# Rebuilding the prologue of a split-precision attention kernel, with eight matmuls issued twice

**Profiler page.** How to read it: one execution, slowest core, us unless ns; L and a number is a source line. 1 busy time by engine, 2 the same in 40 slices (tenths; PEclk the granted TensorE clock), 3 DMA queues, 4 the chain that set the end, 5 groups by cost and what they waited for, 6 DMA issues and landing times.

```text
span 301.9 us, 4451 instructions; the slowest of 8 cores (297.3 to 301.9 us)
## 1 busy us (share of the span) xinstructions
PE 285.6 (95%) x1450; PEld 231.6 (77%) x1450; DVE 212.1 (70%) x423; ACT 199.5 (66%) x410; POOL 207.4 (69%) x217
## 2 busy tenths in 40 slices
PE   6669899999999999999999999999999999997995
PEld 4556487677887887788788878887888788676993
DVE  2974614977775878587858577675868799468782
ACT  3474489558558846994598469657955786664452
POOL 5538577446756966588679778956986998645463
PEclk9695799999999999999999999999999999999799
DMA  6530530000000000000000000300000000000000
GB/s 126 167 115 2 208 131 0 2 0 0 2 0 0 1 2 1 0 2 0 0 1 2 1 2 0 130 2 0 1 2 0 1 0 2 1 0 0 2 1 21
DMA packets 2406, 7.02 MB, mean 23 GB/s; under 512 B 525, under 2 KB 1230, under 8 KB 2254
## 3 DMA queue, kind: packets, MB, share of 16 engines
q1 hardware_dynamic: 1950, 6.60, 7.0%
q10 hardware_dynamic: 432, 0.13, 0.3%
HBM read 6.60 MB, written 0.13 MB: 22 GB/s over the span
## 4 chain that ended last, share of the span: by engine, by line
PE 84%; DVE 7%; ACT 4%; DMA 2%; issue 1%; POOL 1%; POOLq 0%; SPq 0%; DVEq 0%; ACTq 0%
PE score L1029 10%; PE score L1031 10%; PE score L1030 10%; PE o_ps L1029 9%; PE o_ps L1031 9%; PE o_ps L1030 9%; PE misc L1104 7%; PE misc L1166 2%; PE misc L1167 2%; DMA early<-in_ctx 2%; PE o_ps L1049 2%; PE misc L1105 1%; PE misc L1090 1%; DVE part_max L785 1%; PE misc L1091 1%
## 5 line engine op out<-in xcount | busy, mean ns | idle before, releaser
L500 POOL TENSOR_TENSOR p_lo<-p,p_hi 128x512 fp32r<-128x512 f32 (+1 forms) x118 | 155.0, 1323 | 56.2 <-ACT p_hi L582 47.6
L581 ACT ACTIVATE p<-score 128x512 f32<-128x512 f32 (+1 forms) x120 | 72.7, 606 | 62.7 <-PE score L1031 62.2
L785 DVE TENSOR_REDUCE part_max<-misc 128x1 f32<-128x464 f32 (+1 forms) x128 | 75.7, 632 | 20.9 <-PE misc L1104 19.0
L582 ACT ACTIVATE p_hi<-score 128x512 fp32r<-128x512 f32 (+1 forms) x120 | 72.3, 603 | 0.0
L1029 PE MATMUL score<-g_hi,keys_split 128*128 128x512 f32 (+1 forms) x120 | 47.7, 397 | 1.0 <-DVE g_hi L796 1.0
L1029 PE MATMUL o_ps<-p_hi,keys_split 128*128 128x512 f32 (+1 forms) x120 | 48.6, 405 | 0.0
L1031 PE MATMUL o_ps<-p_lo,keys_split 128*128 128x512 f32 (+1 forms) x120 | 47.4, 395 | 0.0
L1031 PE MATMUL score<-g_lo,keys_split 128*128 128x512 f32 (+1 forms) x120 | 47.3, 394 | 0.0
L1030 PE MATMUL o_ps<-p_hi,keys_split 128*128 128x512 f32 (+1 forms) x120 | 47.2, 393 | 0.0
L1030 PE MATMUL score<-g_hi,keys_split 128*128 128x512 f32 (+1 forms) x120 | 47.2, 393 | 0.0
L1104 PE MATMUL misc<-keys_split,g_hi 128*128 128x464 f32 x96 | 35.0, 421 | 1.0 <-issue 0.7
(11 more groups left out here) (210 smaller groups left out, 516.7 us busy)
## 6 DMA issues: line engine op xcount, KB each, us to landing
early<-in_units SPq DMA_DIRECT2D x2, 960.0 KB, 4.8
early<-in_units SPq DMA_DIRECT2D x1, 1536.0 KB, 7.4
early<-in_ctx SPq DMA_DIRECT2D x2, 384.0 KB, 6.1
early<-in_wv SPq DMA_DIRECT2D x1, 512.0 KB, 4.8
early<-in_wo_t SPq DMA_DIRECT2D x1, 512.0 KB, 7.4
early<-in_wk_t SPq DMA_DIRECT2D x1, 448.0 KB, 8.1
early<-in_wq_t SPq DMA_DIRECT2D x1, 448.0 KB, 8.7
x_in<-in_x SPq DMA_DIRECT2D x1, 128.0 KB, 2.8
```

What stands on the lines that cost most here:

```text
L500: nc.gpsimd.tensor_tensor(p_lo[0:k, n % RP, :], p32[0:k, n % R32, :], p_hi[0:k, n % RP, :].bitcast(F32), ALU.subtract).then_inc(lows_done, 1)
L581: nc.scalar.activation(p32[0:k, n % R32, :], score[0:k, n % SBANKS, :], ACT.Exp)
L582: nc.scalar.activation(p_hi[0:k, n % RP, :], score[0:k, n % SBANKS, :], ACT.Exp).then_inc(exps_done, 1)
L785: nc.vector.tensor_reduce(part_max[:, b, c:c + 1], misc[:, i, 0:width], AX.X, ALU.max).then_inc(emptied[i], 1)
```

**Old kernel.**

- median of 3 runs: 303.45 us (302.12 to 303.49)
- the profiled execution's own time: 303.64 us
- its span on the slowest core (core 6): 301.9 us (cores: 297.3 to 301.9 us)
- mean granted TensorE clock, cores: 0.966 to 0.986 of full speed
- busy: PE, DVE, ACT, POOL: 285.6, 212.1, 199.5, 207.4 us
- granted clock in the first 8 of 40 slices (7.5 us each), in tenths: 9 6 9 5 7 9 9 9
- PE's share of the chain that ended last: 84%

**Reference program.**

```python
x = x + xcond(ctx, layernorm(x), cond)      # x: 8 x 256 x 128, ctx: 8 x 1601 x 128
x = x + ffn(layernorm(x))

def xcond(ctx, latents, shift, scale):
    kv_x = layer_norm(ctx) * ln1_w + ln1_b
    lat = (layer_norm(latents) * ln2_w + ln2_b) * (1 + scale) + shift
    q = lat @ Wq.T                           # 16 heads of 64
    k, v = split(concat(kv_x, lat) @ Wkv.T)  # 1857 keys
    w = softmax(q k / sqrt(64))
    return (w v) @ Wo.T

def ffn(x):                                  # 16 experts of 128, top 2, and a shared part of 256
    gates = sigmoid(top_2(x @ router_w.T))
    moe = sum_e gate_e * down_e(silu(gate(x)) * up(x))
    return moe + shared_down(silu(shared_gate(x)) * shared_up(x))
```

**Patch.** All of it is in the prologue and in the first nine tiles of the main loop.

- The first pair's two key products go into one PSUM bank and are copied out together; a second copy of the folding matrix (`t1k`) serves them.
- The first maxima are cut at the 512-column chunks in which the transposed rows arrive, in the order 1, 0, 2, 3, instead of at 464 columns; the cut holds for the maxima of every pair, the order for the first. The call for the first maxima passes `times=2`; the matmul of chunks 1 and 2 is then issued twice with the same operands and result, that of chunks 0 and 3 once.
- The value weights are loaded and multiplied in two groups of four pairs, at other places between the maxima; their `m1` products are spread out.
- Rows are normalised in other groups, and GpSimd takes four of the tiles. VectorE takes the statistics of the second half of the rows after its first normalisation.
- The high part of the other query weights goes from VectorE to ScalarE, in two parts. On GpSimd the rest of their larger part and of two groups of rows moves behind the start of the main loop (tiles 2, 5 and 8).
- The idle matmuls (`run_idle`) change in number, and four stand round `shift(0)`.

```diff
-MAXW = COLS // 4 // 2 * 2
-MAXR = -(-(SC - 3 * MAXW) // 2) * 2
+MAXR = -(-(COLS - 3 * 512) // 2) * 2
+FIRST_CHUNKS = (1, 0, 2, 3)
+WQ_PARTS = [slice(P, 2 * P), slice(2 * P, PAIRS * P)]
+LATE_ROWS = {5: 2, 8: 3}
...
-WARM_LATENTS, WARM_KEYS, WARM_ROWS, WARM_WEIGHED = 9, 2, 4, 2
+WARM_LATENTS, WARM_KEYS, WARM_ROWS, WARM_SHIFT = 11, 4, 2, 2
...
-ACT_ROWS = [range(LATS, LATS + 3), range(KT - 3, KT)]
-DVE_ROWS = [range(LATS + 3, LATS + FULL // 2), range(LATS + FULL // 2, KT - 3)]
-VALUE_PARTS = H // 4
-FIRST_PIECE = 4
+ACT_ROWS = [(2, 3), (10, 11), (12, 13)]
+DVE_ROWS = (4, 5, 6)
+POOL_ROWS = [(7,), (8, 9), (14,)]
+VALUE_STEPS = [("vw", 0, 0), ("vw", 0, 1), ("m1", 0), ("m1", 1), ("vw", 1, 0), ("vw", 1, 1), ("m1", 2), ("m1", 3),
+               ("m2", 0), ("m2", 1), ("m2", 2), ("m2", 3)]
+VALUE_AT = {step: n + 1 for n, step in enumerate(VALUE_STEPS)}
...
-    return (j % 4, j // 4) if p == 0 else (j // 4, j % 4)
+    return (j % 4, FIRST_CHUNKS[j // 4]) if p == 0 else (j // 4, j % 4)
...
-            sp.dma_start(wv[:, :, :], a["wv"]).then_inc(value_in, 16)
-            sp.dma_start(wo_t[:, :, :], a["wo_t"]).then_inc(value_in, 16)
+            for g in range(2):
+                pairs = slice(4 * g, 4 * g + 4)
+                sp.dma_start(wv[:, pairs, :], a["wv"][:, pairs, :]).then_inc(value_in[g], 16)
+                sp.dma_start(wo_t[:, pairs, :], a["wo_t"][:, pairs, :]).then_inc(value_in[g], 16)
...
-            sp.wait_ge(value_copied, VALUE_PARTS)
-            sp.wait_ge(wq_split, 1)
+            sp.wait_ge(value_copied, VALUE_AT["vw", 1, 1])
+            sp.wait_ge(wq_split, 2)
...
-            for h, (lo, hi) in enumerate(CTX_HALVES):
+            pool.wait_ge(rows_ready, 1)
+            nc.gpsimd.tensor_copy(rows_in[:, 0:LATS, 1:D], normed2[:, :, 1:D]).then_inc(token_rows, 1)
+            def spread_of(h):
+                lo, hi = CTX_HALVES[h]
                 pool.wait_ge(var_done, 2 + h)
                 chain(nc.gpsimd.tensor_tensor(rstd[:, lo:hi], rstd[:, lo:hi], minus_half[:, lo:hi], ALU.pow))
                 nc.gpsimd.tensor_tensor(shrunk[:, lo:hi], shrunk[:, lo:hi], rstd[:, lo:hi], ALU.mult).then_inc(rstd_done, 1)
-                if h == 0:
-                    pool.wait_ge(rows_ready, 1)
-                    nc.gpsimd.tensor_copy(rows_in[:, 0:LATS, 1:D], normed2[:, :, 1:D]).then_inc(token_rows, 1)
+            def normalise(group):
+                for k in POOL_ROWS[group]:
+                    r = rows_of(k)
+                    ins = nc.gpsimd.tensor_scalar(rows_in[0:r, k, 1:D], rows_in[0:r, k, 1:D], mean[0:r, k:k + 1], rstd[0:r, k:k + 1],
+                                                  ALU.subtract, ALU.mult)
+                ins.then_inc(pool_rows, 1)
+            spread_of(0)
+            normalise(0)
...
             pool.sem_inc(lows_done, R32)
+            spread_of(1)
+            normalise(1)
+            normalise(2)
             for j in range(COL_CHUNKS):
                 pool.wait_ge(cols_copied, j + 1)
                 c = columns(j)
                 nc.gpsimd.tensor_tensor(cols_lo[:, c], cols_in[:, c], cols_hi[:, c].bitcast(F32), ALU.subtract).then_inc(cols_split, 1)
...
+                lo, hi = GROUPS[g]
                 pool.wait_ge(high_set, g + 1)
                 if hi == KT:
                     hi = KT - 1
                     nc.gpsimd.tensor_tensor(rows_lo[0:REST, hi, :], rows_in[0:REST, hi, :], rows_hi[0:REST, hi, :].bitcast(F32), ALU.subtract)
                 nc.gpsimd.tensor_tensor(rows_lo[:, lo:hi, :], rows_in[:, lo:hi, :], rows_hi[:, lo:hi, :].bitcast(F32),
                                         ALU.subtract).then_inc(rows_split, 1)
-                if g == 0:
-                    pool.wait_ge(others_wq_high, 1)
-                    nc.gpsimd.tensor_tensor(wq_lo[:, P:], wq_raw[:, P:], wq_hi[:, P:].bitcast(F32), ALU.subtract).then_inc(wq_split, 1)
+            queries_weight_low(0)
+            rows_low(0)
+            rows_low(1)
...
             for n in range(NT):
                 if n in LATE_LOWS:
                     continue
+                if n == 2:
+                    queries_weight_low(1)
+                if n in LATE_ROWS:
+                    rows_low(LATE_ROWS[n])
                 pool.wait_ge(exps_done, n + 1 + SBANKS)
                 pool.wait_ge(values_done, n + 1)
                 k = rows_of(tile_at(n % KT))
...
             act.wait_ge(vec_in, 16)
             act.wait_ge(consts_done, 1)
+            nc.scalar.activation(t1k[:], fold_base[:], ACT.Copy, scale=vec_t[:, 1:2]).then_inc(t1_done, 1)
             chain(nc.scalar.activation(t1[:], fold_base[:], ACT.Copy, scale=vec_t[:, 1:2]))
             nc.scalar.activation(t1[:, 0:1], vec_t[:, 2:3], ACT.Copy).then_inc(t1_done, 1)
             i, n = TURNS.turn(("lat",))
             act.wait_ge(affine_done, 1)
             act.wait_ge(filled[i], n)
             nc.scalar.activation(lat_hi[:], misc[:, i, 0:SX], ACT.Identity, scale=q_affine[:, 0:1], bias=q_affine[:, 1:2]).then_inc(lat_high, 1)
+            nc.scalar.activation(lat_t[:], misc[:, i, 0:SX], ACT.Identity, scale=q_affine[:, 0:1], bias=q_affine[:, 1:2]).then_inc(lat_turned, 1)
+            act.wait_ge(lat_turned, 1)
+            act.sem_inc(emptied[i], 1)
             act.wait_ge(first_wq_in, 16)
             nc.scalar.activation(twice(first_wq_hi), first_wq(), ACT.Copy).then_inc(wq_high, 1)
-            beside(("wk", 0, 0))
...
             queries_high(0)
+            columns_high(0)
+            columns_high(1)
+            weighed_high(0)
+            value_weights_out(("vw", 0, 0))
+            value_weights_out(("vw", 0, 1))
+            columns_copy(0)
+            columns_copy(1)
             act.wait_ge(rstd_done, 3)
             normalise(1)
-            for j in range(COL_CHUNKS):
-                c = columns(j)
-                act.wait_ge(turned_cols, j + 1)
-                nc.scalar.activation(cols_hi[:, c], turned_bank(j)[:, 0:c.stop - c.start], ACT.Copy).then_inc(cols_high, 1)
-                if j == 1:
-                    weighed_high(0)
-            for j in range(COL_CHUNKS):
-                c = columns(j)
-                nc.scalar.activation(cols_in[:, c], turned_bank(j)[:, 0:c.stop - c.start], ACT.Copy).then_inc(cols_copied, 1)
-            for j in range(2 * VALUE_PARTS):
-                value_weights_out(j)
-                if j % 2 == 1:
-                    lo, hi = GROUPS[j // 2]
-                    if hi == KT:
-                        hi = KT - 1
-                        nc.scalar.activation(rows_hi[0:REST, hi, :], rows_in[0:REST, hi, :], ACT.Copy)
-                    nc.scalar.activation(rows_hi[:, lo:hi, :], rows_in[:, lo:hi, :], ACT.Copy).then_inc(high_set, 1)
+            normalise(2)
+            value_weights_out(("m1", 0))
+            value_weights_out(("m1", 1))
+            columns_high(2)
+            columns_high(3)
+            value_weights_out(("vw", 1, 0))
+            value_weights_out(("vw", 1, 1))
+            columns_copy(2)
+            columns_copy(3)
+            queries_weight_high(0)
+            rows_high(0)
+            value_weights_out(("m1", 2))
+            rows_high(1)
+            rows_high(2)
+            rows_high(3)
+            value_weights_out(("m1", 3))
+            queries_weight_high(1)
             for n in range(LEAD):
                 exps(n)
...
                 i, n = TURNS.turn(("max", p, j))
                 dve.wait_ge(filled[i], n)
                 b, c = block_and_chunk(p, j)
-                width = MAXW if c < 3 else SX + MAXR
+                width = 512 if c < 3 else MAXR
                 nc.vector.tensor_reduce(part_max[:, b, c:c + 1], misc[:, i, 0:width], AX.X, ALU.max).then_inc(emptied[i], 1)
...
             ins.then_inc(rows_ready, 1)
-            for h, (lo, hi) in enumerate(CTX_HALVES):
+            def spread_of(h):
+                lo, hi = CTX_HALVES[h]
                 dve.wait_ge((rows_got, rest_got)[h], 16 * (h + 1))
                 row_stats(range(lo, hi))
+                nc.vector.memset(rows_in[:, lo:min(hi, KT - 1), 0:1], 1.0)
+                if hi == KT:
+                    nc.vector.memset(rows_in[0:REST, hi - 1, 0:1], 1.0)
                 nc.vector.tensor_scalar(shrunk[:, lo:hi], mean[:, lo:hi], -1.0, None, ALU.mult)
                 nc.vector.tensor_scalar(rstd[:, lo:hi], moments[:, lo:hi, 1], EPS, None, ALU.add).then_inc(var_done, 1)
-                if h == 0:
-                    nc.vector.memset(rows_in[:, lo:hi, 0:1], 1.0)
-                    i, n = TURNS.turn(("lat",))
-                    dve.wait_ge(lat_high, 1)
-                    nc.vector.tensor_scalar(lat_t[:], misc[:, i, 0:SX], q_affine[:, 0:1], q_affine[:, 1:2], ALU.mult, ALU.add).then_inc(emptied[i], 1)
-                    dve.wait_ge(wq_high, 1)
-                    nc.vector.tensor_tensor(twice(first_wq_lo), first_wq(), twice(first_wq_hi).bitcast(F32), ALU.subtract)
-                    dve.wait_ge(emptied[i], n + 1)
```

(204 more changed lines are left out.)

50 lines of the change are left out of this document (22 added, 28 removed).

**After the run.** Faster: a run takes 0.9% less time than it did.

The changed kernel took a median of 299.9 us in 9 runs (299.46 to 300.81), beside 303.25 us for the kernel before. The ratio of times is 0.991, with a 95% interval of 0.989 to 0.994. The change made the kernel faster by 0.9%, that is by 2.7 us of 303.25 by the ratio (3.35 us between the medians).

The account below looks back on a forecast made before the run. With the clock staying up, VectorE's reductions were taken to bound the prologue, ahead of a main loop nearly filling TensorE. 303.45 - 5.2 (earlier first score) + 1.4 (GpSimd's delay) gave 299.6 us, range 296.0 to 304.0 us.

Parts of the forecast that it names:

- the bound in the prologue: Before the first score: if the clock stays up, VectorE sets the pace, with sixteen reductions taking 11.6 us.
- the gain before the first score: Prologue: first score at 32.8 us instead of 38.00 us, a gain of 5.2 us.
- The forecast of a clock that stays up, with VectorE setting the pace: First maxima: first reduction near 17.5 us, then VectorE's reductions and the shift lead to a first score at 32 us.
- reductions and shift: Prologue from near 17.5 us: 12.9 us of VectorE reductions and about 1.7 us for the shift.
- The term for ScalarE: Prologue: ScalarE's copies, estimated at 17 us of work from about 13 us, allow a first score at 32 to 33 us.
- The eight repeated matmuls: First maxima: repeats cost 1.8 us of TensorE time, fit beside the reductions at full clock and fill pauses.
- The loss beside the first tiles: Start of main loop: GpSimd's postponed rest of the query weights and two groups of rows, charged at 1.4 us.
- The way to the other side, a clock that falls before the maxima nonetheless: Prologue: half clock, first score at 41 to 42 us, kernel about 307.5 us; chance of slower 0.15.

**Why the prediction was right, and where its terms were off.**

The forecast was 299.6 us against 303.45, and the changed kernel took 299.9 us. The direction, the time and the bound in the prologue were right. Two terms of the sum were too small, the gain before the first score (5.2 us forecast, 7.1 measured) and the loss behind it (1.4 forecast, 2.9 measured). Their errors took each other away, and that the time came out within 0.3 us is in part luck.

**Main cause.** The change makes the prologue 7.1 us shorter on the slowest core (first score at 30.93 us instead of 38.00), of which the main loop gives 2.9 us back. On the slowest core, which sets the time, the largest part of the 7.1 us is TensorE's clock: in the kernel before, TensorE stood still for 1.42 us (to 22.37 us; the same length on all eight cores) and then ran at 0.50 of full clock, 1.2 of 2.4 GHz, from 24 to 32 us. Seven idle matmuls in that pause, added to the kernel before with nothing else changed, kept the clock at 1.00 and gave 299.28 us against 303.36 us. They brought the stretch from the first reduction to the first score from 19.3 to 15.7 us on the slowest core. In the changed kernel it is 13.7 us, and the first reduction starts 1.5 us earlier (17.23 us instead of 18.73): 3.6 + 2.0 + 1.5 = 7.1 us. The middle and the last term were not tested apart; the 2.0 us hold the new order and chunks, but also a cast of 1.80 us that VectorE no longer does between the reductions. On the five cores of the kernel before that were at half clock for a shorter time, the clock's part is 2.0 us.

**The forecast of a clock that stays up, with VectorE setting the pace: right.** The granted clock is 1.00 from 8 us to the first score on all cores. The first reduction was forecast at 17.5 us and came at 17.2. VectorE still waited 1.6 us for TensorE between the reductions. For reductions and shift 14.6 us were forecast, and 13.7 us were measured; the four reductions of 322 columns took 0.48 us each where the twelve of 512 took 0.69, which makes 0.8 us of the difference.

**The term for ScalarE: too large.** An estimate of 17 us of copies from about 13 us, which no row or run shows, moved the first score from 32 to 32.8 us. ScalarE was busy for 13.4 us from 13 us to the first score on the slowest core, ended its last copy of the prologue at 30.78 us, and the first score did not wait for it. The forecast gain of 5.2 us was 7.1 us.

**The eight repeated matmuls: not free, and not needed.** They were said to fit beside the reductions. With each matmul issued once, the stretch from the first reduction to the first score was 12.9 instead of 13.7 us, and the clock did not fall in the prologue. The repeats cost 0.8 us of the prologue; the whole time of 298.71 us beside 299.82 us agrees in sign but does not settle it.

**The loss beside the first tiles: right in kind, too small by half or more, wrong in path.** 1.4 us were charged for GpSimd falling behind, as if TensorE would wait for GpSimd. Measured were 2.9 us on the slowest core and 4.3 us between the medians of the cores (262.4 to 266.7 us from first score to end). GpSimd's results were hardly late: up to 65 us it ended no pause of TensorE of 0.3 us or more. But the postponed subtractions shifted its work against VectorE's, so that a one-row add of VectorE, with both operands in SBUF, came 0.43 us into one of them (46.40 beside 45.97 us), with two subtractions of exponentials right behind, and took 3.3 us instead of 0.70. The maxima of the second pair stood behind the add, TensorE waited 3.1 us for them, and on seven of eight cores the clock then fell to half for a while. The one core that kept its clock took 265.2 us to the end instead of 266.7, so the fall cost 1.5 us. 2.8 us (3.1 less the 0.3 us that TensorE waits there in the kernel before) and 1.5 us are the 4.3 us. With the postponed work moved to tiles 9 to 12, the add took 0.71 us, no fall followed, and the kernel took 295.15 us. With the work in front of the main loop it took 296.12 us. With only the add moved behind four reductions, the 3.1 us pause was 0.32 us although GpSimd was as busy as ever, and the kernel took 297.64 us. These runs show that the 4.3 us hang on where the add meets GpSimd's row of subtractions. They do not show why it let two more go first: the same step of later pairs, in the middle of a subtraction with others right behind, took 1.23 us.

The Trainium skill, SBUF — State Buffer, section "SBUF: two separate sides", says that VectorE and GpSimd share one pair of ports, held as an exclusive lock for a whole instruction, and that a VectorE operation with two SBUF inputs and a GpSimd operation that reads SBUF block each other. The traces agree on the blocking, and the reductions, which read PSUM, run at their usual length beside GpSimd: four took 2.28 us beside its subtractions and 2.27 us while it stood still. They show more than one instruction's wait: the add stood through the rest of one GpSimd subtraction and two whole ones (to 49.15 us) before it went through, while in the later pairs it waited for one alone (1.23 us), and where it came as a subtraction ended it took 0.71 us and made the next one wait.

**The way to the other side, a clock that falls before the maxima nonetheless: did not happen.** In both traces of the changed kernel the granted clock is 1.00 from 8 us to the first score on all eight cores, and so it is without the repeats. Of the untraced runs only the mean clock of each core is known (0.988 to 0.998). The prediction's 307.5 us for this case is also less than its own terms add up to: 3 to 4 us of delay and 1.4 us on 303.45 make 308 to 309 us.

**What to carry to other kernels.**

Look for the pause ahead of a stretch at half clock before rebuilding it: a few idle matmuls in that pause can be worth as much as a new order. When work is postponed on GpSimd, look for the VectorE instruction with two SBUF operands that now meets it in mid-instruction, and at what stands behind that one; such a meeting mostly cost 0.5 us here, but once 2.6 us, and the cost came out on a third engine. A sum that comes out right can hold two errors, so compare its terms, here the start of the main loop and the time behind it, with the trace one by one.

**What the runs showed of the hardware.**

- In the kernel before, the granted clock fell to half behind the 1.42 us pause ahead of the value pairs, on all eight cores, and with seven idle matmuls in the pause on none. In the changed kernel it did not fall in the prologue, on any core, and behind the 3.1 us pause near 47 us it fell on seven of eight. The Trainium skill, TensorE: Matmul & The Clock Gate, Part 1, says that the gate's window runs freely, so that the moment of a change varies. The traces fit that, though they do not show the window itself: behind the same pause the clock from 44 to 50 us was 0.83 on one core and 1.00 on others that fell later, and one core kept 1.00.
- An add of 1x512 in fp32 from SBUF takes 0.68 to 0.73 us on VectorE when it comes as a GpSimd subtraction ends or while GpSimd stands still. In the middle of a subtraction it mostly took 1.23 us (five of the eight such adds of the changed kernel's slowest core), and once 3.3 us, with two more subtractions going first. That one was so on all eight cores of the changed kernel's trace (3.28 to 3.30 us).
